# Attention values from three products of rounded and rest parts in place of one fp32 product

### What is the reference?

```python
# X: 4 x 1024 x 128, H = 16 heads of D = 64
qkv = (X @ W_qkv + b_qkv).reshape(b, l, H, 3, D)
Q, K, V = qkv[..., 0, :], qkv[..., 1, :], qkv[..., 2, :]
scores = einsum('bqhd,bkhd->bhqk', Q, K) / sqrt(D) + alibi   # causal
attn = einsum('bhqk,bkhd->bqhd', softmax(scores), V)
return attn.reshape(b, l, H * D) @ W_out + b_out
```

### What was edited?

For pairs 1 to 7 the values come from three fp32r products for each block of tokens, summed in PSUM: rounded tokens by rounded weights, rounded tokens by the rest of the weights, and the rest of the tokens by rounded weights. Each has 128 moving columns. ScalarE makes the rounded value weights (`awvh`) once for each of these pairs, and GpSimd their rest (`awvl`), both in chunks of the pair before. Pair 0 keeps the fp32 product.

```diff
+            awvh, awvl = (fs(n, [P, P], F32R) for n in ("awvh", "awvl"))
...
+                def value_weight_rest(g, first=False):          # GpSimd
+                    pool.wait_ge(awvh_done, g + 1)
+                    nc.gpsimd.tensor_tensor(awvl[:, :], awv[:, :], awvh[:, :].bitcast(F32),
+                                            ALU.subtract).then_inc(awvl_done, 2 if first else 1)
...
                     for c in range(NCH):                        # GpSimd, pair
...
+                        if c == 6 and not end:
+                            value_weight_rest(it + 1, first)
...
-                def values(g, b, bank, free=None):              # TensorE
+                def values(g, b, bank, free=None, first=False):
                     if free is not None:
                         pe.wait_ge(*free)
+                    if not first:
+                        pe.wait_ge(awvl_done, g + 1)
+                        for n in range(4):
+                            t = slice((4 * b + n) * P, (4 * b + n + 1) * P)
+                            to = psum[:, bank, n * P:(n + 1) * P]
+                            mm(to, hh[:, t], awvh[:, :], start=True, stop=False)
+                            mm(to, hh[:, t], awvl[:, :], start=False, stop=False)
+                            last = mm(to, hl[:, t], awvh[:, :], start=False, stop=True)
+                        last.then_inc(av_done, 1)
+                        return
                     pe.wait_ge(awv_in, g * 32 + 32)
                     for n in range(4):
                         last = mm(psum[:, bank, n * P:(n + 1) * P], h[:, (4 * b + n) * P:(4 * b + n + 1) * P],
...
+                def rounded_value_weight(g, first=False):       # ScalarE
+                    act.wait_ge(awv_in, g * 32 + 32)
+                    act.wait_ge(av_done, g * 2)
+                    fn(awvh[:, :], awv[:, :], ACT.Copy).then_inc(awvh_done, 2 if first else 1)
...
                             keys(it + 1, 1 - q, c // 2 % 2, c // 4, 1 if c == 0 else 0)
+                        if c == 5 and not last:
+                            rounded_value_weight(it + 1)
```

More of the change, by code:

```diff
@@ L137, in program @@
         y_set = sem("y_set")
+        awvh_done, awvl_done = map(sem, ("awvh_done", "awvl_done"))
         ahh_done, ahl_done, awh_done, awl_done = map(sem, ("ahh_done", "ahl_done", "awh_done", "awl_done"))
@@ L340, in rest_of_h, with pair @@
                                             ALU.subtract).then_inc(ahl_done, 1)
-                def pair(it, first=False, last=False):
+                def value_weight_rest(g, first=False):
+                    pool.wait_ge(awvh_done, g + 1)
+                    nc.gpsimd.tensor_tensor(awvl[:, :], awv[:, :], awvh[:, :].bitcast(F32),
+                                            ALU.subtract).then_inc(awvl_done, 2 if first else 1)
+                def pair(it, first=False, last=False, end=False):
                     if first:
@@ L372, in attn @@
                 pair(s * APAIRS + (APAIRS - 2), last=True)
-                pair(s * APAIRS + (APAIRS - 1), last=True)
+                pair(s * APAIRS + (APAIRS - 1), last=True, end=True)
             pool.wait_ge(ones_set, 2)
@@ L832, in entry_rows @@
                     it = s * APAIRS
-                    values(it, 0, 0, (alo_done, it * 4 + 1))
+                    values(it, 0, 0, (alo_done, it * 4 + 1), first=True)
                     first_rows((0,))
@@ L854, in first_pair @@
                     weighted(it, 0, 0)
-                    values(it, 1, 0, (alo_done, it * 4 + 3))
+                    values(it, 1, 0, (alo_done, it * 4 + 3), first=True)
                     first_rows((4,))
@@ L1243, in first_pair @@
                             keys(g, 1, c - 5, 1, 0)
+                        if c == 5:
+                            rounded_value_weight(g, True)
                         if c == 7:
```

### What did one profiled run look like?

The page is one execution under the profiler, slowest core; times in us unless marked ns, Lnnn a source line. Parts: engine busy times, 40 slices in busy tenths (PEclk is TensorE's granted clock), DMA queues, the critical chain, the costliest instruction groups (busy, mean ns, idle before and its releaser), DMA issues. The chain is left out here.

```text
span 2964.6 us, 59349 instructions
## 1 busy us (share of the span) xinstructions
PE 2725.5 (92%) x19154; PEld 1671.4 (56%) x19282; DVE 2045.7 (69%) x4302; ACT 2028.7 (68%) x5130; POOL 1306.5 (44%) x1346
## 2 busy tenths in 40 slices
PE   5998999999999899999989989999999988999998
PEld 4673455467666455456766545556666654554665
DVE  6776666578776666667777666666777766665776
ACT  4775666678677566677777666667777766666776
POOL 3332555534432355553443235556345314555533
PEclk8999999999999999999999999999999999999999
DMA  2000111000000011100000011100000001110000
GB/s 91 26 2 21 39 35 39 2 1 2 10 26 1 21 38 37 36 2 1 2 10 26 1 38 38 35 23 2 1 2 27 9 1 40 38 35 21 1 1 8
DMA packets 41309, 58.58 MB, mean 20 GB/s; under 512 B 9168, under 2 KB 30288, under 8 KB 40784
## 3 DMA queue, kind: packets, MB, share of 16 engines
q1 hardware_dynamic: 41040, 55.21, 6.0%
HBM read 53.09 MB, written 2.10 MB: 19 GB/s over the span
## 5 line engine op out<-in xcount | busy, mean ns | idle before, releaser
L1151 ACT ACTIVATE aprobs<-psum,acol 128x512 f32<-128x512 f32 (+3 forms) x768 | 404.4, 577 | 368.7 <-PE psum L706 292.8
L365 POOL TENSOR_TENSOR acc<-acc,aprobs 128x512 f32<-128x512 f32 (+3 forms) x512 | 449.4, 899 | 298.7 <-ACT aprobs L1151 298.7
L1575 DVE CUSTOM_DVE_ANT_0 lsq<-psum,arow 128x512 f32<-128x512 f32 (+3 forms) x768 | 397.0, 554 | 241.7 <-PE psum L677 128.5
L282 POOL TENSOR_TENSOR rot<-rot,tsin 128x512 f32<-128x512 f32 x260 | 332.4, 1282 | 465.3 <-DVE tsin L1366 465.1
L1033 ACT ACTIVATE psum<-psum,negm 128x128 f32<-128x128 f32 x1024 | 355.5, 361 | 55.4 <-DVE negm L1377 54.9
L291 POOL TENSOR_TENSOR rot<-rot,rn 128x512 f32<-128x512 f32 x260 | 266.0, 1044 | 280.1 <-ACT rn L1018 280.1
L701 PE MATMUL psum<-aqq,akk 128*128 128x512 f32 (+3 forms) x768 | 322.9, 421 | 10.6 <-ACT aprobs L1151 5.2
L722 PE MATMUL psum<-aprobs,v 128*64 128x512 f32 (+3 forms) x1536 | 332.4, 511 | 0.0
L513 PE MATMUL psum<-pt,vw 64*128 64x128 f32 x2048 | 281.1, 283 | 12.6 <-ACT pt L1038 12.6
L513 PEld LDWEIGHTS psum<-pt,vw 64*128 64x128 f32 x2048 | 244.6, 187 | 56.2 <-issue 40.2
L703 PE MATMUL psum<-aqm,akl 96*128 96x512 f32 (+3 forms) x768 | 270.0, 352 | 0.0
(11 more groups left out here) (174 smaller groups left out, 6134.3 us busy)
## 6 DMA issues: line engine op xcount, KB each, us to landing
arow<-a_rows SPq DMA_DIRECT2D x64, 512.0 KB, 4.7
awq<-a_proj SPq DMA_DIRECT2D x64, 64.5 KB, 1.8
xn<-xt SPq DMA_DIRECT2D x5, 512.0 KB, 3.4
tab<-tables SPq DMA_DIRECT2D x2, 1024.0 KB, 8.8
awv<-a_val SPq DMA_DIRECT2D x32, 64.0 KB, 3.8
abv<-a_bv SPq DMA_DIRECT2D x32, 64.0 KB, 3.9
awo<-a_out SPq DMA_DIRECT2D x32, 64.0 KB, 1.8
out<-x SPq DMA_DIRECT2D x4, 512.0 KB, 3.2
```

The costliest lines, as they stand in the source:

```text
L282: nc.gpsimd.tensor_tensor(r, r, tsin[:, i, :], ALU.add).then_inc((addq_done, addk_done)[i], 1)
L365: nc.gpsimd.tensor_tensor(to, to, new, ALU.add).then_inc(acc_done[j], 1)
L1151: fn(aprobs[:, c % 3, j, 0:qn], psum[:, 4 + j, 0:qn], ACT.Exp, bias=acol[:, q, j, kb:kb + 1], scale=D ** -0.5).then_inc(ap_done[j], 1)
L1575: last = nc.vector.tensor_tensor_reduce(junk[:, j, 0:kn], psum[:, bank + j, 0:kn], arow[:, j, k:k + kn], 1.0, -3e38, ALU.add, ALU.max, acc ...
```

### How long did it take before?

| what | us |
|---|---|
| median of 3 runs | 2965.96 (2964.43 to 2967.62) |
| the profiled execution: its time | 2966.49 |
| its span in the profile | 2964.6 |
| TensorE busy with products (PE) | 2725.5 (92%) |
| TensorE busy with weight loads (PEld) | 1671.4 (56%) |
| VectorE busy | 2045.7 (69%) |
| ScalarE busy | 2028.7 (68%) |
| GpSimd busy | 1306.5 (44%) |

### What happened to the run time?

New time over old: 1.0076, so slower.

The median is 2988.56 us after the change (2986.72 to 2990.79, 4 runs) and 2965.23 us before (2964.43 to 2967.62, 4 runs): 23.3 us more, a ratio of 1.0076 with a 95% interval of 1.0063 to 1.0089 (the two medians alone give 1.0079). The profiled execution after took 2988.13 us, with a span of 2986.3 us; that span is 21.7 us longer than the one before.

The account below looks back on a forecast made before the run. The prediction took TensorE to set the pace: 56 calls of `values`, each 0.46 us longer, add 26 us, with side work on ScalarE and GpSimd uncounted. It predicted 2991 us, range 2978 to 3001 us.

Parts of the forecast that it names:

- TensorE sets the pace here: In the attention, ScalarE waits for TensorE's masked scores 58.3 us of 240, and GpSimd waits for ScalarE 57.4 us.
- the growth of a call moves all that follows: TensorE works in program order; no wait behind a call of `values` takes up its growth, 0.46 us in each of 56.
- a narrow fp32r pass costs about as much as one of the two passes of an fp32 product: In `values`, fp32 passes take 0.130 us; two fp32r passes just ahead take 0.14 and 0.12 us, so three replace two.
- 0.125 us for a pass, 1.50 us for a call and 26 us in all: Twelve passes in a call of `values`, 0.46 us more than now; 56 calls add 26 us, between 22 and 36.
- counted nothing for the rounding on ScalarE and the subtraction on GpSimd: Rounding about 0.31 us for each of 28 pairs, additions pushed back about a microsecond; waits cover both, so neither counted.
- ScalarE waits for TensorE half of the time: Reason for not counting ScalarE's rounding of about 0.31 us a pair: the engine waits for TensorE half of the time.
- way to the other side: L703's 0.12 us is the mask's load; fp32r passes run at 0.065 us, call 0.78 us, 2951 us; chance of faster 0.08.

### Why the kernel became slower, as forecast

The main cause: each call that makes values now needs 12 passes on TensorE in place of 8, each of the new passes goes at the pace of the loads of 128 stationary columns (0.11 us from load to load), and little behind the call takes the time up. A pass is one product with the load of its stationary side; an fp32 product shows as two passes, an fp32r product as one. A call took 1.04 us before and 1.46 us after; 56 calls make 23.8 us, and the time rose by 23.3 us, from 2965.23 to 2988.56 us.

- The forecast said that TensorE sets the pace here and that the growth of a call moves all that follows. That held: a pair is about 0.78 us longer, of 0.85 us that its two calls grew by, and with one of the three products left out the kernel took 2964.96 us, the time of before.
- It said that a narrow fp32r pass costs about as much as one of the two passes of an fp32 product, so that three replace two. That held closely: with two fp32r products for each block, so 8 passes, a call took 1.02 us, against 1.04 us for the 8 passes of the four fp32 products.
- It took 0.125 us for a pass, 1.50 us for a call and 26 us in all, and named 2991 us (2966 + 26 makes 2992). This term was slightly too large: a call takes 1.46 us, 0.122 us for each of its 12 passes; from start to start they stand 0.115 us apart, and what follows starts 0.20 us after the last. The forecast lay 2.4 us above the measured time.
- It counted nothing for the rounding on ScalarE and the subtraction on GpSimd, and gave as a reason that ScalarE waits for TensorE half of the time. That reading was too high: in the trace before, ScalarE stood idle ahead of its exponentials for 62.7 of 200 us, about a third. The term itself held within the measurement: with that work kept and the fp32 product put back, the kernel took 2965.9 us, 1.0004 of before (0.9995 to 1.0014). GpSimd's additions were pushed back but caught up at the next chunk, where GpSimd waited 0.68 us for ScalarE.
- It read the price of a narrow fp32r pass off two neighbouring rows without knowing what sets it. In its way to the other side it named a change of weights as the possible cause, to the load behind the pass and not its columns, and supposed that then a row of such passes runs at 0.065 us each. That a load sets the price was so; that a row of such passes would then be fast was not. With 64 in place of 128 moving columns in two of three products the kernel took 2987.87 us and a call 1.44 us, with hardly a gain; with 64 in place of 128 stationary columns it took 2964.05 us and a call 1.05 us. So the pass is set by the loads of the row itself, which 128 stationary columns of fp32r keep at 0.11 us with 128 moving columns and with 64.

The loads of the kernel before read the same way. Its fp32 call, on the timeline of the loads:

```profile
1145.86 0.99 PEld L659 LDWEIGHTS psum<-awv,h 128*128 128x128 f32 x8
```

Eight loads of 0.19 us within 0.99 us start (0.99 - 0.19) / 7 = 0.114 us apart, as the 12 loads do after the change. For the fp32 product this was read from the trace only and not tried with a narrower stationary side, and its columns are a rival there. Products with 512 moving columns in the same trace, three of fp32r and two of fp32:

```profile
1162.34 0.39 PE L649 MATMUL psum<-hh,awqh 128*128 128x512 f32 x1
1162.57 0.40 PE L650 MATMUL psum<-hl,awqh 128*128 128x512 f32 x1
1162.81 0.39 PE L651 MATMUL psum<-hh,awql 128*128 128x512 f32 x1
1578.41 1.02 PE L555 MATMUL psum<-h,wm 128*128 128x512 f32 x2
1579.26 1.02 PE L554 MATMUL psum<-h,wm 128*128 128x512 f32 x2
```

An fp32r pass takes 0.23 us to the next start, an fp32 pass 0.43 us (0.85 us for the two passes of L555). By these rows 128 columns would stream in an estimated 0.06 us in fp32r and 0.11 us in fp32. So the fp32r pass gains by its faster stream where the columns are many, while at 128 columns the load of 0.11 us hides that gain; for the fp32 pass its load and its columns cost about the same, and which of them sets it stays open.

By the Trainium skill, TensorE: Matmul & The Clock Gate, section "LDWEIGHTS (loading the stationary operand)", a load takes its number of columns divided by 1.2, in ns; by that rule an estimate is 107 ns for 128 columns and 53 ns for 64. The traces agree, with 0.11 and 0.06 us from load to load (a single load is recorded as 0.19 and 0.14 us, and the loads overlap). By the Trainium skill, same page, section "Back-to-back issue gap", the measured spacing is about 81 ns for each product of 128 columns in a stream of loads and products; the fp32r passes here stand at 0.115 us, and the measurement decides.

### What carries over to other kernels?

For fp32r products with few moving columns, count the loads of the stationary side and not the columns that stream: here 12 passes at 0.11 us from load to load replaced 8, and halving the moving columns of two products in three gave hardly anything (2987.87 us in one run against 2988.56 us). Splitting an fp32 product into three fp32r products therefore has to be priced at the width at hand: at 128 columns it made a call of 1.04 us into one of 1.46 us, while at 512 columns three fp32r products start 0.23 us apart, about 0.70 us in all, against 0.85 us for the two passes of one fp32 product. And when side work on other engines is suspected, put the old product back with the side work kept; here that kernel (2965.9 us against 2964.63 us) showed that the side work cost at most 0.14%.

### What did the runs show that was not expected?

Fewer moving columns moved the starts of products and saved next to nothing. With 64 moving columns in two of three products the distance between two products shrank to 0.08 us in one place (1111.35 to 1111.43 us), but the one before it was 0.15 us, and three products still took 0.34 us (1111.20 to 1111.54 us), the distance of three loads. In the forecast the 0.12 us between a narrow fp32r product and the product behind it, which adds the causal mask, had been taken as the price of a pass of 128 columns; the runs show that for fp32r passes behind one another the price, 0.11 us, is that of 128 stationary columns.
